# Spacing the slots of a table of pairs 64 bytes apart, and filling the table during attention

## The diff under test

`PAIR = 16` numbers (64 bytes) become the distance between two slots of `table`; a pair still has 8 bytes, at the start of its slot. With it:

- `table` has 16 numbers a slot (2.16 MB instead of 0.27 MB), and so have the spare rows that fill it. The fill moves from the pass n == 2 of the projections to SP's place behind the loads that follow the TR of chunk 1, in attention.
- The indirect writes see the table as rows of 2 numbers, so `slot_i` is multiplied by 8; they still write 128 times 8 bytes.
- A block's pairs are read as rows of 4 whole slots, 256 bytes instead of 32, and DVE takes the first two numbers of each slot with a stride.
- `iota_be` (71 times 8 numbers) becomes `iota_b` (71 numbers, broadcast over the experts), so `const` has 348 columns in place of 845.

```diff
@@
+PAIR = 16
@@
-for _n, _w in (("ident", P), ("rev8", E), ("first_slot", E), ("iota_be", NB * E), 
-               ("quarter", 1), ("own", QP), ("pairs", 2 * TOP_K * NT), ("spare_pairs", 2 * P)):
+for _n, _w in (("ident", P), ("rev8", E), ("first_slot", E), ("iota_b", NB), 
+               ("quarter", 1), ("own", QP), ("pairs", 2 * TOP_K * NT), ("spare_pairs", PAIR * P)):
@@
-        table = dram("table", [TABLE, 2])
+        table = dram("table", [TABLE, PAIR])
@@
-        block_quads = sb("block_quads", [P, NQ, 2 * QP])
+        block_quads = sb("block_quads", [P, NQ, PAIR * QP])
@@ block.sync, loop over the chunks of the projections
-                if n == 2:
-                    spare = io["const"][:, CONST["spare_pairs"][0]:CONST["spare_pairs"][1]]
-                    blocks_of = table.rearrange("(b r) a -> b (r a)", r=P)
-                    for b in range(0, TABLE // P, P):
-                        m = min(P, TABLE // P - b)
-                        sp.dma_start(blocks_of[b:b + m, :], spare[0:m, :]).then_inc(s_table, 16)
@@ block.sync, attention, item TR
                     if n < 2:
                         load_unit(1, (n,))
+                    if n == 1:
+                        spare = io["const"][:, CONST["spare_pairs"][0]:CONST["spare_pairs"][1]]
+                        blocks_of = table.rearrange("(b r) a -> b (r a)", r=P)
+                        for b in range(0, TABLE // P, P):
+                            m = min(P, TABLE // P - b)
+                            sp.dma_start(blocks_of[b:b + m, :], spare[0:m, :]).then_inc(s_table, 16)
@@ block.gpsimd
-                            out=table[:, :], out_offset=bass.IndirectOffsetOnAxis(ap=slot_i[:, q, tt:tt + 1], axis=0),
+                            out=table.rearrange("r (s a) -> (r s) a", a=2), out_offset=bass.IndirectOffsetOnAxis(ap=slot_i[:, q, tt:tt + 1], axis=0),
@@ row_numbers
-                    quad = block_quads[:, k % NQ, :].rearrange("p (g a) -> p a g", a=2)
+                    quad = block_quads[:, k % NQ, :].rearrange("p (g a) -> p a g", a=PAIR)[:, 0:2, :]
@@ slots
-                    i = nc.vector.tensor_copy(slot_i[:, q, t0:t0 + m], pick[:, 0:m])
+                    i = nc.vector.tensor_scalar(slot_i[:, q, t0:t0 + m], pick[:, 0:m], float(PAIR // 2), None, ALU.mult)
@@ block_list
-                chain(nc.vector.tensor_tensor(by_block, over_b(ends), cf("iota_be").rearrange("p (b e) -> p b e", e=E), ALU.is_le))
+                chain(nc.vector.tensor_tensor(by_block, over_b(ends), cf("iota_b").rearrange("p (b a) -> p b a", a=1).broadcast_to([P, NB, E]), ALU.is_le))
```

More of the change, by code:

```diff
@@ L71, in constants @@
     put("first_slot", (np.arange(E) * T)[None])
-    put("iota_be", np.repeat(np.arange(NB), E)[None])
+    put("iota_b", np.arange(NB)[None])
     put("quarter", np.arange(P)[:, None] // QW)
@@ L77, in constants @@
     put("pairs", pairs.reshape(P, -1))
-    spare = np.zeros((P, P, 2), np.float32)
+    spare = np.zeros((P, P, PAIR), np.float32)
     spare[:, :, 0] = T + np.arange(P)[None]
@@ L1450, in block_list @@
                 chain(nc.vector.scalar_tensor_tensor(block_slot, eid, float(T // P), start, ALU.mult, ALU.subtract))
-                chain(nc.vector.tensor_tensor(block_slot[0:1, :], block_slot[0:1, :], cf("iota_be")[0:1, :].rearrange("p (b e) -> p b e", e=E)[:, :, 0], ALU.add))
+                chain(nc.vector.tensor_tensor(block_slot[0:1, :], block_slot[0:1, :], cf("iota_b")[0:1, :], ALU.add))
                 chain(nc.vector.tensor_scalar(start_i[:, :], block_slot[0:1, :], float(QW), None, ALU.mult))
```

## What the kernel has to compute

```python
x = x + attention(layernorm(x))          # 8 heads of 16, causal, rope, exact gelu on Q and K
xt = layernorm(x).reshape(4096, 512)
scores = sigmoid(xt @ gate_w.T)          # 8 experts
top_scores, top_idx = top_k(scores, 2)
top_scores = 2.5 * top_scores / (sum(top_scores) + 1e-20)
h, u = xt @ w1[e], xt @ w3[e]            # hidden width 352
routed = sum over the 2 chosen e of top_scores * ((silu(h) * u) @ w2[e])
shared = (silu(xt @ sw1) * (xt @ sw3)) @ sw2
x = x + routed + shared
```

## The kernel as it stood

| what | value |
|---|---|
| median of 3 runs | 1513.74 us (1513.59 to 1517.65) |
| span of the profiled execution | 1524.5 us |
| busy: PE, DVE, ACT, POOL | 1408.5, 894.5, 508.0, 451.3 us |
| DMA queue of SP, share of 16 engines | 24.5% |
| DMA queue of POOL, share of 16 engines | 14.3% |

### One profiled run, no edit

How to read it: one execution, slowest core, us unless ns; L and a number is a source line. 1 busy time by engine, 2 the same in 40 slices (tenths; PEclk the granted TensorE clock), 3 DMA queues, 4 the chain that set the end, 5 groups by cost and what they waited for, 6 DMA issues and landing times.

```text
span 1524.5 us, 21932 instructions
## 1 busy us (share of the span) xinstructions
PE 1408.5 (92%) x6059; PEld 702.8 (46%) x6060; DVE 894.5 (59%) x2655; ACT 508.0 (33%) x1042; POOL 451.3 (30%) x431
## 2 busy tenths in 40 slices
PE   6997899999999999899899983799999999999996
PEld 3552223333433333455455542455555555555553
DVE  4898998888788764678687754233333333333331
ACT  4662466666676777112021121011111111111110
POOL 0000000000000000000222242677777777777771
PEclk9997999999999999999999996899999999999998
DMA  7685310310320000566677661244444444444442
GB/s 223 218 240 158 76 39 4 83 38 5 71 55 5 5 5 24 156 185 183 155 177 187 169 98 47 46 70 69 70 69 69 70 69 69 69 70 69 69 69 35
DMA packets 124855, 136.81 MB, mean 90 GB/s; under 512 B 37047, under 2 KB 86591, under 8 KB 124775
## 3 DMA queue, kind: packets, MB, share of 16 engines
q1 hardware_dynamic: 101350, 96.56, 24.5%
q0 software_dynamic: 21520, 37.84, 14.3%
q10 hardware_dynamic: 1904, 1.46, 0.3%
HBM read 87.03 MB, written 48.83 MB: 89 GB/s over the span
## 4 chain that ended last, share of the span: by engine, by line
PE 72%; DVE 13%; DMA 6%; issue 5%; ACT 2%; POOL 1%; SPq 1%; ACTq 0%; DVEq 0%; POOLq 0%
PE psum L1051 27%; PE psum L1062 14%; PE psum L964 9%; PE psum L946 7%; PE psum L928 6%; PE psum L878 3%; DVE arena L1244 3%; DVE psum L1242 2%; PE psum L1034 2%; DMA xq<-xn_rows 2%; DMA xn_rows<-xg 2%; PE psum L949 1%; DVE stats L1125 1%; PE psum L1025 1%; DMA attn_cur<-attn_rows 1%
## 5 line engine op out<-in xcount | busy, mean ns | idle before, releaser
L1051 PE MATMUL psum<-arena,xg_t 128*128 (+2 forms) x1648 | 519.3, 469 | 20.2 <-DVE xg_t L1214 19.9
L1051 PEld LDWEIGHTS psum<-arena,xg_t 128*128 128x128 f32 x1648 | 312.2, 195 | 182.1 <-issue 31.9
L786 ACT ACTIVATE arena<-psum 128x512 f32<-128x512 f32 (+3 forms) x640 | 303.1, 536 | 170.7 <-PE psum L946 84.6
L648 POOL DMA_INDIRECT table<-const,slot_i x64 | 62.3, 973 | 856.4 <-DVE slot_i L1429 750.2
L664 POOL DMA_INDIRECT xq<-xn_rows,quad_rows x284 | 271.4, 956 | 97.1 <-issue 86.5
L1062 PE MATMUL psum<-arena,act_t 128*128 (+3 forms) x618 | 282.5, 593 | 1.2 <-ACT act_t L814 0.7
L1244 DVE TENSOR_REDUCE arena<-psum 128x1 f32<-128x512 f32 x384 | 251.3, 684 | 40.2 <-PE psum L928 39.6
L928 PE MATMUL psum<-arena 96*128 96x512 bf16 (+3 forms) x640 | 217.9, 359 | 18.3 <-DVE arena L1242 9.9
L1325 DVE TENSOR_TENSOR act_sb<-psum,silu 128x352 f32<-128x352 f32 x103 | 54.0, 524 | 279.4 <-ACT silu L836 195.0
L946 PE MATMUL psum<-arena 99*128 99x512 bf16 (+3 forms) x640 | 214.3, 352 | 1.5 <-ACT arena L786 0.4
L836 ACT ACTIVATE silu<-psum 128x352 f32<-128x352 f32 x103 | 47.7, 463 | 462.8 <-PE psum L1051 419.0
(11 more groups left out here) (138 smaller groups left out, 891.7 us busy)
## 6 DMA issues: line engine op xcount, KB each, us to landing
arena<-qk_parts SPq DMA_DIRECT2D x48, 256.0 KB, 6.0
arena<-in_w SPq DMA_DIRECT2D x16, 704.0 KB
arena<-in_x SPq DMA_DIRECT2D x32, 256.0 KB, 4.3
x<-in_x SPq DMA_DIRECT2D x32, 256.0 KB
xn_rows<-xg SPq DMA_DIRECT2D x32, 256.0 KB
xq<-xn_rows SPq DMA_DIRECT2D x128, 64.0 KB
out_rows<-y_sb SPq DMA_DIRECT2D x32, 256.0 KB
qk_parts<-arena SPq DMA_DIRECT2D x16, 384.0 KB, 3.2
```

The lines of the kernel that those rows point to most:

```text
L786: nc.scalar.activation(probs[:, at_b % PS, d * P:], psum[:, NA + at_b % NBK, 0:CH - d * P], ACT.Exp, scale=float(HD) ** -0.5).then_inc(s_e, 1)
L1051: i = nc.tensor.matmul(psum[:, bank + k % 2, 0:w], xg_t[:, k % 2, c, :], rhs, start=c == 0, stop=c == DC - 1)
```

## Forecast, written ahead of the run

The kernel is bound by matmuls on PE, so only PE's idle or slow stretches can be won. Spacing -20.5 and smaller `const` -0.4 make about -21; 18 taken off the median 1513.74 gives 1496 us, range 1487 to 1515.

## Measured

Faster: a run takes 1.4% less time than it did.

| kernel | median, us | lowest to highest | runs |
|---|---|---|---|
| before | 1515.70 | 1513.59 to 1520.02 | 4 |
| changed | 1492.22 | 1490.61 to 1494.55 | 4 |

The ratio is 0.9855, with a 95% interval of 0.9831 to 0.9879: 23.5 us faster. The profiled execution of the changed kernel took 1494.55 us, of which its span is 1492.5 us.

What follows compares the result with a forecast made beforehand.

Steps and rivals of the forecast that it cites:

- The spacing: Shared stage: slots 64 bytes apart stop table writes from slowing other transfers; whole disturbance goes, -20.5 us.
- The wait at 747 us with its slow stretch: Shared stage: PE's 6.82 us wait for attention rows and 1.73 us of slow up-projection go, together 8.55 us.
- The step that was 15.05 us: PE, 880.69 to 895.74 us: 6.38 us too long, less 2.11 for the group's end; 4.27 us to win.
- The step that was 16.05 us: PE, 904.78 to 920.83 us: 5.27 us to win, plus 2.45 from the slow stretch behind, together 7.72.
- Pair reads: Routed blocks: reads of 8 KB instead of 1 KB, issued three blocks ahead; 0 to +0.3 us, taken as 0.
- The smaller `const`: Start of the kernel: fewer bytes beside the weights PE first waits for; 0.86 us at most, taken as -0.4.
- The fill: Attention: 2.16 MB fill hidden in idle engines, about 176 to 184 us, before the maxima of chunk 2; 0.
- From span to median: Whole run: profiled span 10.8 us above the median, so a run wins 10 to 25 us; 18 taken.
- a small write has its own price wherever it lands: Rival, table writes: stalls stay at any spacing, only -0.4 us, time 1513.3; chance 0.21.
- Part of it goes: Rival, table writes: they no longer meet but each still costs; a third to half goes, 1503 to 1508; chance 0.13.
- the fill that holds up attention: Rival, attention: fill ends at 198 us, chunk 2 starts 8 us late; 1521 or 1504; chance of slower 0.05.
- the regions that fall together: Rival, table: experts' regions 256 KB apart fall on one part of memory, stalls grow, +10, 1524; chance 0.03.

Runs made afterwards that it cites:

- the first experiment: Changed kernel with slots 8 bytes apart again (`PAIR` 2 instead of 16), all else as changed: 1520.30 us, ratio 0.9994 to the kernel before.

## Review

### Why the prediction was right

1496 us were predicted, and 1492.22 measured. By its steps:

**The spacing, predicted -20.5, with the rest of the late transfers left out.** What brings the gain is shown: the first experiment undoes `PAIR` alone and all stalls return; 64 bytes between neighbours inside the old 32 KB remove them; the run without writes shows that nothing is left to gain that can be measured. Its three parts, read in the same way from the trace after:
- The wait at 747 us with its slow stretch: gone, 8.55 us, as forecast.
- The step that was 15.05 us: 11.20 now, so 3.85 instead of 4.27.
- The step that was 16.05 us: 10.75 now, 5.30 won; but the up-projection behind it still runs slow, 6.04 instead of 7.40 us, as PE's wait at the group's end stays. 1.36 in place of 2.45, together 6.66 instead of 7.72.

That is 19.1 of 20.5. The other side of it is larger: the shared stage lost 24.8 us in all, so some 7 (24.8 - 8.55 - 3.85 - 5.30 = 7.1) lie outside the three parts, where I had put no more than 4. More than half of them stand at one place, the group's end that I had taken as hardly disturbed and from which I took the 2.11 us:

```profile
856.74 4.95 PE L1051 MATMUL psum<-arena,xg_t 128*128 128x360 f32 x16
...
869.54 7.44 PE L1051 MATMUL psum<-arena,xg_t 128*128 128x360 f32 x16
```

```profile
869.50:877.00 7.50, 7.50 (x19) 4.55 (x18) 5.01 (x19) 0.48 (x1) 5.25 (x6) 0.66 0.63 152
```

Before, the two steps from 856.74 over 869.54 to 880.69 us took 12.80 and 11.15 us, with a slow up-projection of 7.44 us at a granted clock of 0.66; in the changed kernel they are 11.40 and 8.66 (846.98, 858.38, 867.04). That is 3.9 us. The stores around it were late by 1.5 us each (3.62 and 3.71 us), but no run ties this loss to them alone. And the hole lost 2.2: 1.36 of the up-projection, and about 0.9 because the last write lands in 2.14 us instead of 3.04, which I had not counted. The sum of this term in the profiled pair was 27, not 20.5.

**Pair reads, predicted 0:** 1.54 us against 1.51. **The smaller `const`, predicted -0.4:** the wait for the weights is 10.1 us instead of 10.7:

```profile
PE psum L860 <- DMA arena<-in_wc: 10.1, 1, 10.1
```

That is not shown to be its doing: the first experiment has the small `const` too and waits 10.8 us, and ten other kernels with it wait 9.6 to 10.4.

**The fill, predicted 0.** SP's queue and a window of the changed kernel:

```profile
161.49 0.76 SPq L530 DMA_DIRECT2D arena<-arena  x1
...
166.73 5.88 SPq L539 DMA_DIRECT2D table<-in_const  x3
...
191.01 0.80 SPq L530 DMA_DIRECT2D arena<-arena  x1
```

```profile
176.00:180.00 4.00, 3.65 (x19) 0.87 (x17) 4.00 (x10) 2.28 (x4) 0.00 (x0) 1.00 0.78 289
180.00:184.00 4.00, 3.84 (x26) 0.97 (x18) 3.65 (x9) 2.28 (x4) 0.00 (x0) 1.00 0.00 0
```

It ends before 180 us. The maxima of chunk 2 are 1.5 us later than before the change, but not through the fill: the unaltered kernel profiled again issues them at 189.51, the kernel with twice the fill at 189.36, and the one with the fill in the projections at 191.35.

**From span to median.** I had taken 18 of 21, because I could not place the 10.8 us by which the profiled span stood above the median. That compared two measures: in the runs for which both are known a span is about 2 us shorter than the time of its execution (1492.5 and 1494.55), so the execution of before was rather 12.8 us above the median. 6.0 of them are the hesitation of ACT shown above and had nothing to do with stalls. Where the rest lies is open; some of it may well be larger stalls, since without the hesitation the profiled pair still differs by 26 us and the medians by 23.5. The two errors, too little for the stalls and too much caution about the span, leaned the same way: the median fell by 21.5 us from the 1513.74 that was known (23.5 from that of the four runs), where 18 was said. How much there is to win depends on the chip, which nothing on record before the run could tell: on another chip the same kernel won 18.9 us, and on a third it won 25.8 with the fill in the projections.

**The rivals.** That a small write has its own price wherever it lands fell with the runs without writes and with 64 bytes inside 32 KB. The Trainium skill (DMA: Bandwidth & Descriptors, Specifications) has transfers below 512 bytes done as read-modify-write, and says nothing there of how they lie to each other. Read as a price for each small write, whatever its place, it does not fit this kernel: the same 64 transfers of 128 times 8 bytes cost between nothing that can be measured and 28 us of the stage by where the slots lie. How the memory does them no run here shows. "Part of it goes", the fill that holds up attention, and the regions that fall together did not come; the reverse of the last is true at 8 bytes, where regions 256 KB apart do better than 32 KB (1506.45 against 1520.30 us on one chip).

**What was wrong in the reasons.** I had put the unit in which writes meet at 64 bytes. At 16 bytes, with four pairs to 64, the stage is already within 1 us of the best, and the median within 3 us of the run without writes on the same chip. Either the unit is smaller, or a few that meet cost little and only a run of eight does; the runs don't tell these apart. That the writes come from different DMA engines and block each other at the memory was part of the reasoning too; no run looks at either.

### What to carry to other kernels

In this kernel a scattered write of a few bytes costs the engine that issues it nothing extra (0.97 us of POOL each, before and after), and costs the transfers of the other queue a great deal if its neighbours in memory are written at about the same time. It shows as a DMA share of 0.76 to 0.97 at about 100 GB/s, a third of the usual rate for the share, in a stretch with no bytes to explain it, and as stores on another queue that land in 5 to 9 us instead of 2; look for the tiny transfers nearby before blaming the large ones. Padding each item to 32 bytes, or handing out slots with a stride, removed it here, 16 bytes nearly so, and the padding is nearly free when its fill and its wider reads fall into an idle stretch. And before a large term is taken smaller to be safe against a long profiled span, look for the span's excess in stretches that the change doesn't touch.

### What the runs showed of the hardware that I had not expected

- 16 bytes between slots do almost all that 64 do (mean step 2.49 against 2.20 us, and 3.18 with slots 8 bytes and regions as far apart, 64 KB).
- At 8 bytes the distance of the eight regions matters between 32 KB and 36 KB or more, and hardly beyond: 1509.18, 1507.35 and 1506.45 us at 36, 64 and 256 KB, on three chips.
- What the 32 KB add differs by chip, or by session, which no run takes apart: the median of the kernel before was 1512.2, 1513.7, 1515.7 and 1521.6 us in the four comparisons, while kernels with slots 32 bytes or more apart all had medians from 1492.2 to 1496.3. So such a change is worth 1.1 to 1.8%, by the chip.
- A DRAM-to-DRAM fill of 2.16 MB behind other loads ended within about 13 us of its issue (166.73 to before 180 us), and the engines showed up to 429 GB/s while one ran (the 128-byte version's 172 to 176 us), against the 304 GB/s of the earlier trace rows.
